# A four-layer transformer kernel: order of the score fills in the attentions, and one stage for the loads and the modulation

## The diff under test

In both attention functions the products for the maxima now follow their masks directly, ahead of the wait and the masks of the probability fill. The two opening stages become one: c is loaded first, then the four weights, the constants, and x last; the exponential waits for c alone, each layer's matmuls for their own weights, and the stage ends when x and the constants are in.

```diff
--- before.py
+++ after.py
@@ -65,23 +65,8 @@
         return self.sems[-1]
 
 
-def load_stage(nc, x_dram, xT, consts, dram):
-
-    with ExitStack() as ctx:
-        st = Stage(nc, ctx, "load")
-        loaded = st.sem("loaded")
-        names = list(consts)
-        block = ctx.enter_context(nc.Block())
-
-        @block.sync
-        def _(sp):
-            sp.dma_start(xT[:, :], x_dram).then_inc(loaded, 16)
-            for n in names:
-                sp.dma_start(consts[n][:, :], dram[n]).then_inc(loaded, 16)
-            sp.wait_ge(loaded, 16 * (1 + len(names)))
-
-
-def modulation_stage(nc, mod, dram):
+def modulation_stage(nc, mod, xT, consts, dram):
+
 
     with ExitStack() as ctx:
         st = Stage(nc, ctx, "mod")
@@ -93,24 +78,32 @@
         size = st.sb("size", [P, 2 * 4, NBATCH])
         sign = st.sb("sign", [P, 2 * 4, NBATCH])
         ps = st.ps("ps", [P, 4 * 6, NBATCH])
-        loaded, exped, stepped, multiplied = (st.sem(n) for n in ("loaded", "exped", "stepped", "multiplied"))
+        c_in, x_in, exped, stepped, multiplied = (st.sem(n) for n in ("c_in", "x_in", "exped", "stepped", "multiplied"))
+        w_in = [st.sem(f"w_in{n}") for n in range(4)]
+        names = list(consts)
         block = ctx.enter_context(nc.Block())
 
         @block.sync
         def _(sp):
             for n in range(4):
-                sp.dma_start(cT[:, n, :], dram[f"c{n}"]).then_inc(loaded, 16)
-                sp.dma_start(w[:, n, :], dram[f"wmod{n}"]).then_inc(loaded, 16)
+                sp.dma_start(cT[:, n, :], dram[f"c{n}"]).then_inc(c_in, 16)
+            for n in range(4):
+                sp.dma_start(w[:, n, :], dram[f"wmod{n}"]).then_inc(w_in[n], 16)
+            for n in names:
+                sp.dma_start(consts[n][:, :], dram[n]).then_inc(x_in, 16)
+            sp.dma_start(xT[:, :], dram["xT"]).then_inc(x_in, 16)
+            sp.wait_ge(x_in, 16 * (1 + len(names)))
 
         @block.scalar
         def _(act):
-            act.wait_ge(loaded, 128)
+            act.wait_ge(c_in, 64)
             act.activation(e[:, :, :], cT[:, :, :], ACT.Exp, scale=-1.0).then_inc(exped, 1)
 
         @block.tensor
         def _(pe):
             pe.wait_ge(stepped, 3)
             for n in range(4):
+                pe.wait_ge(w_in[n], 16)
                 for j in range(6):
                     mm = pe.matmul(ps[:, 6 * n + j, :], w[:, n, j * P:(j + 1) * P], silu[:, n, :],
                                    start=True, stop=True)
@@ -612,15 +605,13 @@
                             masks(slot[(1 + 2 * k) % 3], mask_s)
                         else:
                             half_masks(slot[(1 + 2 * k) % 3], mask_s, (0, 1))
+                        scores_for_max(fp, k)
                     if b is not None:
                         wait_for_slot(s, 2 + 2 * k)
                         if band:
                             masks(slot[(2 + 2 * k) % 3], mask_t)
                         else:
                             half_masks(slot[(2 + 2 * k) % 3], mask_t, (1, 0))
-                    if f is not None:
-                        scores_for_max(fp, k)
-                    if b is not None:
                         if k == 0:
                             pe.wait_ge(sem("m_copied"), after(b, 1, 1))
                         scores(bp, m_rows[bp % 2], k)
@@ -2980,8 +2969,7 @@
         hT = st.sb("hT", [P, TOK])
         mod = st.sb("mod", [P, 4 * 6, NBATCH])
         consts = {"ident": st.sb("ident", [P, P]), "ones_over_d": st.sb("ones_over_d", [P, P])}
-        load_stage(nc, dram["xT"], xT, consts, dram)
-        modulation_stage(nc, mod, dram)
+        modulation_stage(nc, mod, xT, consts, dram)
 
         def factor(layer, j):
             return lambda b: mod[:, 6 * layer + j, bass.ds(b, 1)]
```

## The program it belongs to

```python
def _silu(x):
    return jax.nn.silu(x)
...
    mod = (_silu(L0_c) @ L0_wmod).reshape(L0_c.shape[0], 6, 1, -1)
    sa, ca, ga, sb, cb, gb = (mod[:, 0], mod[:, 1], mod[:, 2], mod[:, 3], mod[:, 4], mod[:, 5])
    ga = (2 * (ga >= 0) - 1) * jnp.maximum(jnp.abs(ga), 0.25)
    gb = (2 * (gb >= 0) - 1) * jnp.maximum(jnp.abs(gb), 0.25)
    h = _layernorm(x, axis=-1) * (1 + ca) + sa
    x = x + ga * _L0_attn_ref(h, L0_attn_Wq, L0_attn_Wk, L0_attn_Wv, L0_attn_Wo)
...
            scores = jnp.einsum('bhtd,bhsd->bhts', q, k) * scale
            causal = jnp.triu(jnp.ones((T, T), dtype=bool), k=1)
            scores = jnp.where(causal[None, None], -jnp.inf, scores)
            attn = jax.nn.softmax(scores, axis=-1)
            attn = jnp.nan_to_num(attn, nan=0.0)
            out = jnp.einsum('bhts,bhsd->bhtd', attn, v)
```

## The kernel as it stood

| what | before |
|---|---|
| median of 3 runs (lowest to highest) | 3984.28 us (3984.05 to 3996.31) |
| the profiled execution, and its span | 3975.66 us, 3973.8 us |
| mean granted TensorE clock | 0.88 |
| PE busy (matmul) | 2992.9 us, 75% |
| DVE busy | 2107.4 us, 53% |
| ACT busy | 1551.5 us, 39% |
| POOL busy | 839.3 us, 21% |
| one reduction of a causal or banded maxima fill (DVE L765), mean | 861 ns, x384 |
| one reduction of a differential maxima fill (DVE L1251), mean | 956 ns, x256 |
| one exponential of a causal or banded fill (ACT L659), mean | 740 ns, x384 |

### Profiler output for the unedited kernel

One profiled execution on the slowest core, in us unless ns is written; L12 is line 12 of the kernel. 1 busy time (PEld: TensorE's weight loads), 2 busy tenths in 40 slices (PEclk: granted clock), 3 DMA queues, 4 the chain that ended last, 5 costly groups with the idle time before them and its releaser, 6 DMA issues. The chain is left out here.

```text
span 3973.8 us, 75974 instructions
## 1 busy us (share of the span) xinstructions
PE 2992.9 (75%) x28961; PEld 1718.6 (43%) x28961; DVE 2107.4 (53%) x4489; ACT 1551.5 (39%) x3101; POOL 839.3 (21%) x891
## 2 busy tenths in 40 slices
PE   4877368866997799948877877997388886587644
PEld 2554245523554344414444443442255553255433
DVE  2776552233554422235665642225699998376562
ACT  2444212212334222224443434336687773444410
POOL 1220017702110244422121201330000000122003
PEclk8999579976998899969999987999599999699867
DMA  2332034312331333223333312222200002233123
GB/s 82 96 92 65 7 118 104 40 28 67 96 92 53 88 97 96 82 45 71 79 70 70 68 49 55 72 66 86 67 7 13 13 7 87 58 100 90 50 64 104
DMA packets 288303, 267.59 MB, mean 67 GB/s; under 512 B 104314, under 2 KB 230788, under 8 KB 283684
## 3 DMA queue, kind: packets, MB, share of 16 engines
q1 hardware_dynamic: 274852, 252.70, 23.5%
q0 software_dynamic: 13120, 10.27, 1.9%
HBM read 182.06 MB, written 80.78 MB: 66 GB/s over the span
## 5 line engine op out<-in xcount | busy, mean ns | idle before, releaser
L659 ACT ACTIVATE att_prob<-att_slot 128x768 f32<-128x768 f32 (+1 forms) x384 | 283.2, 740 | 409.0 <-PE att_slot L559 276.8
L765 DVE TENSOR_REDUCE att_neg<-att_slot 128x6 f32<-128x768 f32 (+1 forms) x384 | 329.4, 861 | 192.5 <-PE att_slot L534 108.5
L1251 DVE TENSOR_REDUCE att_neg<-att_slot 128x6 f32<-128x768 f32 x256 | 244.7, 956 | 225.7 <-PE att_slot L1061 223.9
L1172 ACT ACTIVATE att_prob<-att_slot 128x768 f32<-128x768 f32 x256 | 207.4, 811 | 327.7 <-PE att_slot L1075 327.6
L2887 PE MATMUL e_g_ps<-main_hT,e_in_gate_w 128*128 (+1 forms) x528 | 269.6, 596 | 4.1 <-PEq L1868 2.5
L2899 PE MATMUL e_out_ps<-e_hid,e_in_down_w 128*128 128x512 f32 x528 | 267.3, 597 | 3.5 <-POOL e_hid L2933 3.5
L2933 POOL TENSOR_TENSOR e_hid<-e_mid,e_weight 128x512 f32<-128x512 f32 x128 | 162.1, 1266 | 230.1 <-PE e_out_ps L2899 138.3
L2946 DVE TENSOR_TENSOR e_mid<-e_act,e_u_ps 128x512 f32<-128x512 f32 x128 | 87.9, 687 | 230.1 <-PE e_u_ps L2890 217.7
L1767 DVE TENSOR_TENSOR ssm_moved<-ssm_kept,ssm_feed_ps 128x256 f32<-128x256 f32 x512 | 188.3, 406 | 9.3 <-PE ssm_feed_ps L1642 9.2
L1761 DVE SCALAR_TENSOR_TENSOR ssm_kept<-ssm_decay_ps,ssm_states 128x256 f32<-128x256 f32 x512 | 190.2, 410 | 1.2 <-DVE ssm_states L1772 0.8
L2921 ACT ACTIVATE e_act<-e_g_ps 128x512 f32<-128x512 f32 x136 | 81.1, 597 | 269.4 <-PE e_g_ps L2887 269.4
(11 more groups left out here) (575 smaller groups left out, 6530.2 us busy)
## 6 DMA issues: line engine op xcount, KB each, us to landing
e_weight<-spread_rows SPq DMA_DIRECT2D x256, 128.0 KB, 2.9
stack_rows<-att_parts SPq DMA_DIRECT2D x192, 96.0 KB, 2.3
e_weight<-spread_rows SPq DMA_DIRECT2D x64, 256.0 KB, 3.1
o_rows<-att_o_sb SPq DMA_DIRECT2D x48, 256.0 KB, 2.9
att_o_in_rows<-o_rows SPq DMA_DIRECT2D x192, 64.0 KB
att_qst<-stack_rows SPq DMA_DIRECT2D x96, 96.0 KB
att_kst<-stack_rows SPq DMA_DIRECT2D x96, 96.0 KB
o_diff_rows<-att_o_sb SPq DMA_DIRECT2D x16, 512.0 KB, 2.6
```

Of the source, the lines that this page charges most:

```text
L659: act.activation(prob[(k // 2) % 2][:, 2 * (k % 2):2 * (k % 2) + 2, :], x[:, :, 0:SW], ACT.Exp, scale=SCALE).then_inc(sem("exped"), 1)
L765: dve.tensor_reduce(neg[:, 2 * k:2 * k + 2, :], x, AX.X, ALU.max, negate=True).then_inc(sem("maxed"), 1)
L1172: act.activation(prob[(k // 2) % 2][:, 2 * (k % 2):2 * (k % 2) + 2, :], slot_of("t", k)[:, :, 0:SW], ACT.Exp, scale=SCALE).then_inc(sem("e ...
L1251: dve.tensor_reduce(neg[:, :, k, :], x, AX.X, ALU.max, negate=True).then_inc(sem("maxed"), 1)
```

## Forecast, written ahead of the run

TensorE was taken to set the pace in the causal and differential attentions, stopped mainly by waits for VectorE's reductions. Gains 50 + 27 + 1 + 11 = 89 us, less 7: 3984 - 82 = 3902 us, range 3868 to 3945.

## On the chip

Run time went down by 1.7%.

| what | before | after |
|---|---|---|
| median | 3984.16 us | 3922.53 us (3916.72 to 3927.85) |
| ratio to before, 95% interval | | 0.9828 [0.9809, 0.9847] |
| span of the profiled execution | 3973.8 us | 3914.9 us |
| mean granted TensorE clock | 0.88 | 0.868 |

The account below looks back on a forecast made before the run.

Parts of the forecast that it names:

- four gains: Causal attentions 50 us, differential attention 27 us, banded attention about 1 us, opening 11 us; together 89 us.
- 7 us taken off for new stops or a lower clock: Whole kernel: deducted for stops that turn up elsewhere or a lower granted clock under a denser TensorE, leaving 82 us.
- the fourth, the differential attention's: Differential attention: 83 stops, averaging 0.41 us, shrink by 0.33 us each, saving 27 us.
- 50 us by 0.33 us of moved work in each stop: Two causal attentions: 152 stops, averaging 0.63 us, shrink by 0.33 us each; most do not vanish.
- The opening: With c first and alone awaited, modulation matmuls start near 7 to 8 us and x loads under them; about 11 us saved.
- the price of the new order itself at nothing: Reordered attentions: the change adds and removes no matmul; no cost for the order itself was entered in the sum.
- The banded attention: Banded attention stage: the reordering gains about 1 us.
- The forecast's way to a slower kernel: Causal and differential stages, 1,300 us: clock a twelfth lower costs about 108 us, ending near 4003 us; slower given 0.03.

## Review

### Why the prediction was right, and why one of its terms was not

The forecast was 3902 us, faster, with a range of 3868 to 3945; measured were 3922.5 us. Its sum had four gains and 7 us taken off for new stops or a lower clock. Three gains came out within about 5 us of their terms; the fourth, the differential attention's, missed by 25 us, and the range was wide enough for that.

**The main cause of the outcome.** 45 of the 62 us come from the two causal attentions: 346.5 to 323.5 us and 346.7 to 324.8 us, with the same PE busy time (249 to 251 us). With the new order in these two alone and the new opening the kernel's ratio was 0.9853 [0.9811, 0.9895], not to be told from the whole change (0.9828). TensorE stands less before VectorE's reduction with nothing to do: stops of 95.4 us in 152 became 52.9 us in 114. The forecast was 50 us by 0.33 us of moved work in each stop; the stops lost 42.5 us, 0.28 us for each of the 152. As foretold, most shrank and did not vanish; 38 are gone.

**The opening**, forecast at 11 us, gave 12.6 us in the trace (the modulation's matmuls start at 6.14 instead of 18.77 us) and, changed alone, 13.5 us with an interval from 7 to 20. The exponential was done by 4.2 us, and the matmuls began before the 7 to 8 us that the forecast took.

**The differential attention**, forecast at 27 us, gave 2.3 us. This is the step that failed: the forecast put the price of the new order itself at nothing, noting only that no matmul is added or removed. The stops did go, from 34.3 us to 2.1 us, and smaller waits shrank with them, 46 us of idle time in all. But here the masks are matmuls over 128 rows and the products are over 48, and each change between the two forms cost 0.10 us: 1.36 us for a pair with four changes, 1.15 us with two, 0.96 us with none. The reordering doubled the changes. As an estimate: where a pair had a stop, the order saved about 0.36 us (1.72 us, as from 2038.85 to 2040.57 us before, to 1.36 us), 30 us for 83 stops; in the other 157 or so of the 240 pairs it cost 0.21 us, 33 us. The smaller waits gave some 14 us more, and the clock took back about 7. The trace of the kernel before had it: masks followed by masks start 0.23 us apart, masks followed by products 0.31 us. The 0.33 us for a stop had been read from the causal attention, where the masks have 64 rows and cost nothing extra beside the products. With masks cut to 64 rows the same reordering shortened the stage from 674.4 to 640.5 us, 34 us, so the reasoning on the stops was sound and the price of the change of form was what it lacked. The 44 us by which PE's busy time rose are this price and, for about 7 us, the clock.

The Trainium skill, in "TensorEngine Tiling (Array Packing)", section "Key Properties", says that a change of tiling mode, as opposed to a change of tile, drains TensorE. The traces agree as far as the time goes: 0.10 us for each change between masks of 128 rows and products of 48 rows, none between masks of 64 rows and those products. The drain itself isn't seen in them.

**The banded attention**, forecast at 1 us, came out 1.0 us longer. That is two effects that cancel. At the higher clock an average pair went from 1.34 to 1.23 us, about 12 us over 120 pairs: half of the pairs had a short stop between the two sets of masks (0.54 us for 0.22), which the list of waits leaves out. But the stage was at the lower clock (1.2 GHz) for 133 us, 99 before, as worked out from its mean granted clock. Over three profiles of each order it took 365.3, 367.8 and 372.3 us in the old one with 92, 99 and 109 us at the lower clock, and 362.5, 369.7 and 368.8 us in the new one with 114, 131 and 133 us. In the old order each us more at the lower clock came with about 0.4 us more of length, so by this estimate the clock took back 10 us or more. That the denser order lowers the clock here is suggested by three profiles against three, and not shown.

**The granted clock.** The forecast's way to a slower kernel was a clock a twelfth lower in the three stages where TensorE sets the pace. It fell from 0.91 and 0.89 to 0.89 and 0.88 in the causal ones and from 0.90 to 0.89 in the differential one. The largest fall was in the banded one, from 0.87 to 0.82, which the forecast had not counted among them. In the whole run the mean went from 0.88 to 0.868, but the profile of before had a high one: in 13 later runs of the kernel before it was 0.868 to 0.878. There the time goes with the clock: 3983.16 us at 0.878, 4007.86 us at 0.869. The differential stage was at the lower clock for 18 us more, which accounts for about 7 us of its 44 us of added busy time. With its old order the same stage once had the lower clock for 176 us, longer than the 156 us with the new, so there nothing ties it to the order.

### What to carry to other kernels

Before matmuls are reordered to fill a stop, write down the rows that each uses and count the changes of form in the old and in the new order; a stop removed and two changes added can cancel. Read the starts as well as the list of waits: short stops stand in the first alone. If small matmuls over the full array (masks, identities) stand between products that use half of it, cut them to the products' form together with the new order: here one stage of 695.0 us came to 692.7 us by the order alone, to 674.4 us by the form alone, and to 640.5 us by both. A moved piece of work that shortens a stop helps only in the iterations that have one, while its price is paid in all of them.

### What the runs showed of the hardware

- A change between mask matmuls over 128 rows and products over 48 rows, two side by side, costs about 0.10 us at the higher clock, in either direction (0.31 against 0.23 us, 0.27 against 0.18 us; 1.36, 1.15 and 0.95 us for a pair with four, two and no changes).
- Four mask matmuls of 64 rows, two by two side by side, take as long to issue as two of 128 rows (in the differential stage 0.23 us for 256 columns to two banks), so the smaller form cost nothing.
- The same kernel took 3983.16 us at a mean granted clock of 0.878 and 4007.86 us at 0.869; the clock differs from run to run with the program unchanged.
